# Mask preparation in a gated cross-attention kernel: three small operations move from VectorE to GpSimd, eight steps later

## The edit

VectorE keeps the row maxima at step 4 and signals them. GpSimd, at step 12 and behind its own operation on the low probabilities, waits for the maxima and for that operation, sets the three rows of ones, makes the flags and multiplies the identity. VectorE's wait for the second layer's weights goes, since GpSimd makes them itself ahead of its loop.

```diff
--- before.py
+++ after.py
@@ -71,7 +71,7 @@
              104: (("inverse", 1, 0), ("inverse", 1, 1)), 105: (("inverse", 1, 2), ("inverse", 1, 3)), 106: (("scale", 1, 0),),
              108: (("sigmoid", 1, 0),), 109: (("sigmoid", 1, 1),), 110: (("sigmoid", 1, 2),), 111: (("sigmoid", 1, 3),)}
 PIECES = 4
-MASK_AT, KEEP_AT, SEARCH_AT = 0, 4, 40
+MASK_AT, KEEP_AT, KEEP_ROWS_AT, SEARCH_AT = 0, 4, 12, 40
 
 LOWS = 3
 CT_LOAD, CX_LOAD = (-1, 0, 1), (4, 5, 6)
@@ -546,6 +546,14 @@
                         pool.wait_ge(sem(f"turned_lo{tau % RING}"), 16 * (tau // RING))
                     hi, lo = (rows[:, 0:NK] for rows in prob_rows[tau % RING])
                     pool.tensor_tensor(lo, prob_f[tau % RING], hi, ALU.subtract).then_inc(sem("p_lo"), 1)
+                if g == KEEP_ROWS_AT:
+
+                    pool.wait_ge(sem("keep_max"), 1)
+                    pool.wait_ge(sem("p_lo"), tau + 1)
+                    pool.memset(mask_rows[SHIFT_ROW:SHIFT_ROW + 3, :], 1.0).then_inc(sem("shift_ones"), 1)
+                    pool.wait_ge(sem("shift_ones"), 1)
+                    link(pool.tensor_scalar(keep[:, 1:2], keep[:, 0:1], 0.0, None, ALU.is_ge))
+                    pool.tensor_scalar(repk[:, :], rep[:, :], keep[:, 1:2], None, ALU.mult).then_inc(sem("repk"), 1)
                 piece = low_piece(g, CT_LOW)
                 if piece:
                     context_T_low(*piece)
@@ -1458,11 +1466,7 @@
                 if g == KEEP_AT:
 
                     dve.wait_ge(sem("mbias"), 1)
-                    link(dve.reduce_max(keep[:, 0:1], mask_rows[0:KS_ROWS, :], AX))
-                    dve.memset(mask_rows[SHIFT_ROW:SHIFT_ROW + 3, :], 1.0).then_inc(sem("shift_ones"), 1)
-                    link(dve.tensor_scalar(keep[:, 1:2], keep[:, 0:1], 0.0, None, ALU.is_ge))
-                    dve.wait_ge(sem("w1_ready"), 1)
-                    dve.tensor_scalar(repk[:, :], rep[:, :], keep[:, 1:2], None, ALU.mult).then_inc(sem("repk"), 1)
+                    dve.reduce_max(keep[:, 0:1], mask_rows[0:KS_ROWS, :], AX).then_inc(sem("keep_max"), 1)
                 if g == SEARCH_AT:
                     search_constants()
                 for part, i, piece in VECTOR_AT.get(g, ()):
```

## The computation

```python
x = x + tanh(g_xattn[0]) * L0_xattn(layernorm(x), ctx, ctx)      # 16 heads of 64, no mask
x = x + tanh(g_ffn[0])   * L0_ffn(layernorm(x))                  # top-k over all tokens of each expert
x = x + tanh(g_xattn[1]) * L1_xattn(layernorm(x), ctx, ctx, mask)
x = x + tanh(g_ffn[1])   * L1_ffn(layernorm(x))

# in L1_xattn, 16 heads of 8
scores = einsum('bhqd,bhkd->bhqk', query, key_) / sqrt(D_K)
scores = where(mask == 0, -1e9, scores)
attn = softmax(scores)
```

## Where the time went without the edit

| | before |
|---|---|
| times, median of 3 | 717.36 us (712.0, 773.47, 717.36) |
| span of the profiled execution, slowest core | 703.6 us (cores 694.9 to 703.6) |
| TensorE busy | 649.2 us, 92% |
| VectorE busy | 460.1 us, 65% |
| ScalarE busy | 477.7 us, 68% |
| GpSimd busy | 504.8 us, 72% |
| DMA queue of the transposes, share of 16 engines | 81.0% |
| chain that ended last | TensorE 55%, issue 12%, VectorE 11%, GpSimd 9%, DMA 9%, ScalarE 4% |

### Profiler output for the unedited kernel

One profiled execution on the slowest core, in us unless ns is written; L12 is line 12 of the kernel. 1 busy time (PEld: TensorE's weight loads), 2 busy tenths in 40 slices (PEclk: granted clock), 3 DMA queues, 4 the chain that ended last, 5 costly groups with the idle time before them and its releaser, 6 DMA issues.

```text
span 703.6 us, 16919 instructions; the slowest of 8 cores (694.9 to 703.6 us)
## 1 busy us (share of the span) xinstructions
PE 649.2 (92%) x6787; PEld 489.6 (70%) x6787; DVE 460.1 (65%) x896; ACT 477.7 (68%) x642; POOL 504.8 (72%) x333
## 2 busy tenths in 40 slices
PE   5898899999999999999998999999999778599977
PEld 4456677777767687777766676877776758477877
DVE  4687666666656655656679565565678668689743
ACT  3597577777767675775977677577768686555541
POOL 6479589898888877996898798699977232358700
PEclk9999899999999999999999999999999899679988
DMA  8579799999999999999999999999999843500000
GB/s 250 167 157 173 165 216 241 222 189 243 209 238 220 216 194 219 213 239 216 199 237 238 248 226 232 196 262 249 200 194 222 185 129 76 208 3 1 2 1 4
DMA packets 370349, 128.43 MB, mean 183 GB/s; under 512 B 354416, under 2 KB 360672, under 8 KB 369888
## 3 DMA queue, kind: packets, MB, share of 16 engines
q1 hardware_dynamic: 358176, 105.59, 81.0%
q10 hardware_dynamic: 12096, 21.77, 11.4%
HBM read 36.82 MB, written 0.11 MB: 52 GB/s over the span
## 4 chain that ended last, share of the span: by engine, by line
PE 55%; issue 12%; DVE 11%; POOL 9%; DMA 9%; ACT 4%; POOLq 0%; SPq 0%; DVEq 0%; ACTq 0%
PE ps L725 17%; PE ps L584 7%; PE ps L586 7%; PE ps L585 7%; DMA W<-third_probabilities 3%; DVE tile_score_maxima L1418 3%; DMA W<-work 3%; PE ps L932 3%; POOL work L548 3%; POOL W L548 2%; PE ps L971 2%; PE ps L910 2%; POOL third_probabilities L548 2%; POOL context_T_low L505 1%; PE ps L1011 1%
## 5 line engine op out<-in xcount | busy, mean ns | idle before, releaser
L1418 DVE TENSOR_REDUCE tile_score_maxima<-ps 128x1 f32<-128x1500 f32 x112 | 192.5, 1719 | 146.2 <-PE ps L586 146.2
L725 PE MATMUL ps<-context_rows,W 128*128 128x128 bf16 (+1 forms) x2688 | 253.6, 221 | 6.3 <-DMA W<-work 3.2
L725 PEld LDWEIGHTS ps<-context_rows,W 128*128 128x128 bf16 (+1 forms) x2688 | 212.8, 97 | 13.6 <-DMA W<-work 3.8
L725 PE MATMUL ps<-context_rows_low,W 128*128 128x128 bf16 x1344 | 167.2, 219 | 0.0
L1083 ACT ACTIVATE work<-ps,minus_maxima 128x1500 f32<-128x1500 f32 x75 | 113.3, 1510 | 67.8 <-DVE minus_maxima L1425 67.8
L548 POOL TENSOR_TENSOR work<-work 128x1500 bf16<-128x1500 f32 x38 | 116.1, 3056 | 38.3 <-ACT work L1093 30.9
L548 POOL TENSOR_TENSOR third_probabilities<-third_probabilities 128x1500 bf16<-128x1500 f32 x37 | 112.6, 3042 | 35.2 <-ACT third_probabilities L1093 31.9
L725 PEld LDWEIGHTS ps<-context_rows_low,W 128*128 128x128 bf16 x1344 | 131.2, 98 | 6.4 <-issue 1.6
L584 PE MATMUL ps<-context_T,queries_outputs 128*128 128x500 bf16 x336 | 128.7, 383 | 1.8 <-DVE rcol L1482 1.6
L586 PE MATMUL ps<-context_T,queries_outputs 128*128 128x500 bf16 x336 | 128.6, 383 | 0.0
L548 POOL TENSOR_TENSOR W<-work,x_rows 128x1500 bf16<-128x1500 f32 x37 | 112.7, 3046 | 20.5 <-ACT x_rows L1093 19.7
(11 more groups left out here) (286 smaller groups left out, 970.4 us busy)
## 6 DMA issues: line engine op xcount, KB each, us to landing
context_rows<-in_ctx_rows ACTq DMA_DIRECT2D x42, 256.0 KB, 4.2
context_T<-in_ctx_T ACTq DMA_DIRECT2D x42, 250.0 KB, 4.5
W<-in_W SPq DMA_DIRECT2D x3, 768.0 KB, 5.2
M_N_split<-in_V SPq DMA_DIRECT2D x1, 2048.0 KB, 8.6
context_rows<-in_ctx_rows SPq DMA_DIRECT2D x6, 256.0 KB, 7.4
context_T<-in_ctx_T SPq DMA_DIRECT2D x6, 250.0 KB, 7.2
queries_outputs<-M_N_split SPq DMA_DIRECT2D x32, 46.9 KB, 2.1
W<-in_W SPq DMA_DIRECT2D x5, 256.0 KB, 4.0
```

The lines of the kernel that those rows point to most:

```text
L725: last = pe.matmul(outputs_of(tau), v[0:n, a, c, :], cx_part(b % 2, low, slice(C * c, C * (c + 1)))[0:n], start=a + c + low == 0, stop=a = ...
L1418: dve.tensor_reduce(m_raw[:, tau % 4:tau % 4 + 1], scores_of(tau), mybir.AxisListType.XY, ALU.max, negate=True).then_inc(sem("m_raw"), 1)
```

## Expected

TensorE was taken to bound the tile loop, so time counts where it stops. From 717.4 us, 7 us came off for stall and slow clock and 1 us on for GpSimd: 711, set to 710 for a lower true start, range 703 to 716.

## On the chip

Change in run time: -0.59%.

The change makes the kernel a little faster: ratio to before 0.9941, 95% interval 0.9913 to 0.9970. The medians of 20 runs each are 704.43 us with the change (699.99 to 708.58) and 710.64 us before (703.24 to 773.47).

The account below looks back on a forecast made before the run.

Parts of the forecast that it names:

- the stop of TensorE behind step 4: TensorE idle from about 68.4 to 72.81, 4.41 us, waiting for scaled outputs that VectorE writes late, behind maximum, ones, flags and kept identity.
- the clock's share: Behind the stall at step 4, clock 0.51 for 6 us; with a stall of some 0.3 us it should hold, another 3 us.
- The start: Time the sum began from: 717.4 us; the lowest time before, 712.0, suggested a true start a little under the median.
- the summed gain of 6 us: Whole loop: 7 us removed for stall and slow clock at step 4, 1 us added for GpSimd's work at step 12.
- The kept identity's 2.41 us: On VectorE at step 4, ending at 72.50 just behind GpSimd's operation at 72.45: most of it probably waiting for GpSimd.
- The stop's size: At step 4, scaled outputs can begin near 68.3 instead of 72.42, so 4.1 us of the stall go.
- GpSimd's share: At step 12, near 107 us, ones, flags and kept identity take 2 to 2.5 us; later transposes charged 1 us.
- The way to slower that had been named: GpSimd's delay passes through transposes as a repeated 3 us stall with clock drop: 721 us; slower by over 2% given 0.03.

## Review

### Why the prediction was right, and the terms that were too large

The prediction named the stop of TensorE behind step 4 and the slow clock after it, took 7 us off for them, put 1 us on for GpSimd, and came to 710 us (703 to 716), within 2%. Measured were 704.43 us and a ratio of 0.9941 (0.9913 to 0.9970), 4.2 us ((1 - 0.9941) x 710.6), where a gain of 6 had been summed. The stop, its cause and its size were right; the clock's share and the time that the sum started from were too large.

**The main cause.** The mask's ones, flags and kept identity stood in VectorE's program ahead of the scaled outputs for which TensorE waited, and VectorE ran them first. TensorE stood 4.41 us (core 1, 68.4 to 72.81), and its clock then ran at 0.51 of full speed from 73 to 79 us. With the change VectorE starts the scaled outputs right behind the maximum, TensorE is busy 6.90 of 7 us and the clock stays at 1.00. Between tile 8 and tile 14 that takes away 6.2 us (32.97 to 26.76; a tile is timed here and below from the start of its reduction on VectorE, mean of 8 cores). With all of VectorE's work left together but put at step 12, the stop appeared there (tile 14 to 20: 32.78 us instead of 26.44) and the time was that of before, ratio 0.9992 (0.9956 to 1.0027). With GpSimd's part moved back to step 4, no stop appeared and the ratio was 0.9937 (0.9906 to 0.9969). So it is the engine that matters, not the eight steps.

**The start: too high, and some luck.** The sum began at 717.4 us, the median of three runs (712.0, 717.36, 773.47), lowered only to 716 or so; twenty runs of the same kernel give 710.64. The forecast of 710 us is therefore 5.6 us above the measured time although its gain was too large, and 704.43 lies within the range by only 1.4 us. From 710.64 the summed gain of 6 us would have given 704.6. That this is nearly the median with the change is luck: the two medians lie 6.2 us apart, but by the ratio the change is worth 4.2 us.

**The kept identity's 2.41 us: right.** The prediction took them for waiting on GpSimd. With VectorE's work at step 12 the same instruction took 2.41 us on one core and 2.80 on another, and ended on both 0.05 us behind GpSimd's subtraction, which had begun 0.66 and 0.27 us ahead of it; GpSimd does the same identity in 0.58 us. The Trainium skill, "SBUF — State Buffer", section "SBUF: two separate sides", says that GpSimd and some of VectorE's instructions need the same pair of ports, that the one to start first holds it for its whole instruction, and that the other is blocked so long. The traces agree in the end times, 105.22 behind 105.17 us and 106.02 behind 105.97, and in that not every instruction is held up: the flags took their 0.15 us inside the same subtraction. They show no port. With the identity alone moved, the stop fell from 4.4 to 2.0 us and the ratio was 0.9933 (0.9902 to 0.9964): the larger half of the stop was this one instruction of 107 x 112 elements, and moving it alone gave as much device time as the whole change, within the intervals.

**The stop's size: right.** 4.1 us were forecast and 4.30 measured (tile 8 to 9: 8.54 to 4.24 us).

**The clock's share: too large.** 3 us were charged, from a window of 6 us at 0.51. Over eight cores it was 1.9 us (tile 9 to 14: 24.43 to 22.52 us), between 1.5 and 2.8 by core. The window of 0.51 was that of core 1, the worst: from 66 to 80 us the clock was 0.76 on it and on two others, and 0.88 on the other five. With a stop of 2.0 us the clock fell on three cores of eight and held on five, and where it fell it cost 1.6 us. The Trainium skill, "TensorE: Matmul & The Clock Gate", Part 1, says that the chip sets this clock by how busy the engine has recently been, and that how much work runs slowly differs from run to run. The trace of the kernel before shows such a difference between the cores of one run: after the same stop of 4.4 us the five tiles took from 24.03 to 25.32 us.

**GpSimd's share: the size of the block was right, its effect isn't settled.** The block is GpSimd's three operations at step 12; 2 to 2.5 us were estimated for it and 2.3 measured. For its effect on TensorE 1 us was charged. At that step TensorE lost nothing on seven cores of eight (tile 14 to 20: 26.44 us as before, 26.83 on core 6). When the ones were written four times and the block grew from 2.3 to 6.5 us, TensorE stopped for 2.4 us, for the low half of the context rows that GpSimd makes right behind it. With the block left out altogether the mean span of the cores fell by 6.0 us, with the block at step 4 by 4.6. The difference is 1.4 us with a standard error of 0.7: a price between nothing and about 3 us.

**What came back.** 6.2 us were gained at the place and 4.2 by the slowest core at the end. From tile 20 to 40 a core needs 89.42 us when TensorE waits for nothing. Kernels in which TensorE had stood before tile 20 took 89.72 us (before), 90.09 (all on VectorE, at step 12), 89.56 (identity alone moved) and 89.83 (ones written four times). Those without a stop took 90.98 (the change), 91.71 (block at step 4) and 91.13 (block left out, cores 4 to 7). Their TensorE waited 1.1 to 1.8 us a core for transposed tiles between tile 14 and tile 40, that of the others 0.1 to 0.5. Each figure is one execution of eight cores, and single cores spread from 89.42 to 96.36 us. So a TensorE that never stood met late transposes more often, by about 1.5 us there, block or no block. That the pause itself lets the transposes get ahead fits the DMA share of 0.36 behind the stop, which is 0.97 with the change, but no run took the pause alone, so it is argued, not shown. From tile 70 to 111 the kernels differ by up to 3 us in single executions: 188.07 before, 190.71 with the change, 187.50 with the block at step 4. There too it is late transposes that cost the time (TensorE waits for them 3.9, 5.9 and 3.5 us a core), but the order fits neither the missing pause nor the block, and what makes them late in one execution and not in another stays open.

**The way to slower that had been named.** The prediction's rival was a stall of 3 us for a late transposed tile with a clock drop of its own, caused by GpSimd's delay and repeated. In the profiled execution with the change such stalls came five times, of 2.0 to 2.6 us, each with the lower clock: twice on core 6 (the first with 0.54 from 133 to 136 us and 5.8 us more from tile 20 to 28) and once each on the cores 0, 1 and 2, between 390 and 430 us; before there was one, of 1.6 us. They took a part of the gain and not all of it. With the block left out the clock fell behind such waits too, eight times between tile 20 and tile 111 (three of them on cores 4 to 7, where the change had two), so GpSimd's delay isn't shown to be their cause.

### To carry over

Look whether, in one engine's program, a job that can wait stands ahead of the result that TensorE needs next; a stop of 4 us cost 6, since the clock fell behind it. A tiny instruction that is far too long should be held against the other engine's timeline: if both end together, it was waiting. And a gain at one place is worth its size only as far as the next limit, here the transposes, lets it through; read the clock's share on all cores, not on the worst. A sum is also no better than the time it starts from: three runs that spread from 712 to 773 us gave a start nearly 7 us too high.

### Not expected of the hardware

A stop of TensorE of 2.0 us was enough for the lower clock on three of eight cores (0.72 from 72 to 78 us on core 5) and not on the other five (1.00 on core 3), in the same execution. With the ones written four times a stop of 2.4 us did the same, three cores and five. The ones took VectorE 1.31 us and GpSimd 1.34 us, although the identity took 2.41 and 0.58: moving the first is worth only the place it frees, moving the second also ends a wait.
